# Forward transform of a spectral convolution: row products of two images by both parts, column products with block-diagonal matrices

**Profiler page.** How to read it: one execution, slowest core, us unless ns; L and a number is a source line. 1 busy time by engine, 2 the same in 40 slices (tenths; PEclk the granted TensorE clock), 3 DMA queues, 4 the chain that set the end, 5 groups by cost and what they waited for, 6 DMA issues and landing times.

```text
span 136.7 us, 4821 instructions
## 1 busy us (share of the span) xinstructions
PE 122.3 (89%) x2060; PEld 92.5 (68%) x2060; DVE 88.1 (64%) x201; ACT 70.6 (52%) x143; POOL 52.7 (39%) x44
## 2 busy tenths in 40 slices
PE   0699998999985979999999979989999999999970
PEld 0699998899974969999999969873322523333330
DVE  0068697879996853654467685999863799922340
ACT  0378448528975245533327766635998329312200
POOL 7993000009979999999800740221400000000000
PEclk9999999999999999999999999999999999999999
DMA  3999899999900037787877999888998849895577
GB/s 87 264 260 267 185 226 276 297 387 401 349 19 7 0 80 157 168 194 171 185 176 171 177 175 161 187 193 173 190 183 160 194 98 201 187 198 126 128 165 142
DMA packets 71892, 25.17 MB, mean 184 GB/s; under 512 B 67904, under 2 KB 68160, under 8 KB 71872
## 3 DMA queue, kind: packets, MB, share of 16 engines
q1 hardware_dynamic: 70784, 24.62, 78.2%
q10 hardware_dynamic: 1088, 0.26, 0.9%
HBM read 14.38 MB, written 4.19 MB: 136 GB/s over the span
## 4 chain that ended last, share of the span: by engine, by line
PE 87%; issue 4%; DVE 3%; DMA 2%; SPq 0%
PE slot L1054 27%; PE slot L883 14%; PE slot L967 11%; PE slot L982 8%; PE slot L942 6%; PE slot L956 5%; PE slot L909 3%; PE aggp L1012 3%; PE slot L905 3%; DMA x_buf<-x 2%; PE small L905 1%; PE aggp L905 1%; DVE kern L781 1%; PE aggp L942 1%; PE small L893 1%
## 5 line engine op out<-in xcount | busy, mean ns | idle before, releaser
L1054 PE MATMUL slot<-w_buf,conv_w 128*32 128x512 f32 (+1 forms) x136 | 31.8, 602 | 0.0
L1054 PE MATMUL slot<-y_buf,conv_w 128*32 128x512 f32 (+1 forms) x136 | 31.6, 602 | 0.0
L883 PE MATMUL slot<-cst,x_buf 128*64 128x64 f32 x512 | 18.8, 240 | 5.2 <-DMA x_buf<-x 4.7
L883 PEld LDWEIGHTS slot<-cst,x_buf 128*64 128x64 f32 x512 | 18.2, 154 | 5.5 <-issue 5.5
L1054 PEld LDWEIGHTS slot<-w_buf,conv_w 128*32 128x32 f32 x136 | 9.5, 109 | 11.2 <-issue 10.8
L822 DVE TENSOR_TENSOR bd_buf<-slot,q_buf 128x512 f32<-128x512 f32 (+1 forms) x17 | 11.0, 666 | 9.4 <-PE slot L1054 9.1
L982 PE MATMUL slot<-cst,t_buf 128*128 128x128 f32 x128 | 15.5, 278 | 0.8 <-issue 0.8
L442 POOL TENSOR_TENSOR x_buf<-y_buf 128x1024 f32<-128x1024 f32 x4 | 7.7, 1933 | 21.2 <-DVE y_buf L710 21.2
L982 PEld LDWEIGHTS slot<-cst,t_buf 128*128 128x128 f32 x128 | 14.7, 192 | 1.4 <-issue 1.2
L614 DVE TENSOR_REDUCE row_sq<-q_buf 128x16 f32<-128x1024 f32 (+1 forms) x9 | 9.8, 1096 | 8.0 <-ACT q_buf L460 7.9
L967 PE MATMUL slot<-cst,r_buf 128*64 128x128 f32 x256 | 14.6, 274 | 0.0
(11 more groups left out here) (128 smaller groups left out, 223.3 us busy)
## 6 DMA issues: line engine op xcount, KB each, us to landing
x_buf<-x SPq DMA_DIRECT2D x16, 256.0 KB, 4.2
w_buf<-w_modes SPq DMA_DIRECT2D x16, 256.0 KB, 5.4
x_buf<-x SPq DMA_DIRECT2D x32, 128.0 KB, 3.2
w_buf<-y_buf SPq DMA_DIRECT2D x16, 256.0 KB, 6.1
out<-bd_buf SPq DMA_DIRECT2D x28, 128.0 KB, 2.8
t_buf<-dft_w SPq DMA_DIRECT2D x4, 288.0 KB, 6.7
t_buf<-x_buf SPq DMA_DIRECT2D x8, 128.0 KB, 2.4
r_buf<-x_buf SPq DMA_DIRECT2D x8, 128.0 KB, 4.0
```

The costliest lines, as they stand in the source:

```text
L883: last = pe.matmul(ps[64 * ri:64 * ri + 64, col:col + 64], x_part(k)[:, i, q, :], const("fwd_h")[:, 64 * ri:64 * ri + 64], start=True, sto ...
L1054: last = pe.matmul(ps[32 * j:32 * j + 32, 32 * u0:32 * u1], cw[r][:, b, k, :], src, start=(k == terms[0][0]), stop=(k == terms[-1][0]))
```

**Old kernel.**

- runs: 139.13 us median of 3 (138.06 to 140.4)
- the profiled execution: 138.54 us
- its span, first to last instruction: 136.7 us
- mean granted TensorE clock: 0.998
- DVE, ACT and POOL busy: 88.1, 70.6 and 52.7 us
- instructions: 4821, of them 2060 MATMUL and 2060 LDWEIGHTS records

**Reference program.**

```python
def _L0_conv_ref(x, weight, fc_w, fc_b):          # x: (8, 32, 64, 64), normalised per channel
    x_ft = jnp.fft.rfftn(x, axes=(-2, -1))
    blk = jnp.einsum('bimn,hiomn->bhomn', x_ft[:, :, :32, :32], weight)
    ...                                            # zero-filled to (64, 33)
    xr = jnp.fft.irfftn(out_ft, s=(H, W), axes=(-2, -1))
    return jnp.einsum('bchw,oc->bohw', xr, fc_w) + fc_b
x = x + _L0_conv_ref(_gn(x), ...)
x = x + _L1_conv_ref(_gn(x), ...)   # 3x3 convolution, kernels from an attention over 16 kernels
```

**Modification.**

1. `fwd_h` is laid out anew, and `f1(k)` has 8 matmuls in place of 32: the stationary operand is one channel pair of both images (128 columns), the moving one the whole `fwd_h` (128 columns, both parts). PSUM partitions are now (image, column), no longer (part, column). Steps alternate between `slot[2]` and `slot[1]`, and wait only for the copies of step k-2. For k > 0 a step waits for both images' loads at its start.
2. `fwd_w` becomes two block-diagonal matrices `fwd_w0` and `fwd_w1` (128 columns). Every `f2_part` is two matmuls with 128 stationary and 128 moving columns, accumulated in PSUM.
3. `sums` runs twice in place of four times, three matmuls each; `pick` twice, on 192 columns in place of 96. The matrices of ones lie in `t_buf`; GpSimd writes seven in place of five.
4. TensorE's order is f1(0..3), pair(0,0), f1(4), sums(0), f1(5), pair(0,1), f1(6), f1(7), pair(0,2), sums(1), pair(0,3), pair(1,0..3), f2(2), and then the mix as before.
5. The loads of step 0 are split by channels, in four of 128 KB. The early constants are 449 columns in place of 225 (112 KB more).

```diff
-        slot_of.update({("f1", k): 2 for k in range(8)})
+        slot_of.update({("f1", k): 2 - k % 2 for k in range(8)})
...
             def f1(k):
 
                 ps = slot[slot_of["f1", k]]
+                for j in range(2):
+                    if k == 0:
+                        pe.wait_ge(xh_in[j], rows_landed(0))
+                    elif j == 0:
+                        pe.wait_ge(xh_in[2 * k], rows_landed(k))
+                        pe.wait_ge(xh_in[2 * k + 1], rows_landed(k))
+                    if k >= 2:
+                        pe.wait_ge((y_act, y_dve)[j], k - 1)
+                    for i in range(4):
+                        col = 512 * j + 128 * i
+                        last = pe.matmul(ps[:, col:col + 128], x_part(k)[:, 4 * j + i].rearrange("p q w -> p (q w)"),
+                                         const("fwd_h"), start=True, stop=True)
+                    last.then_inc(f1_done, 1)
+
+            def sums(t):
+
+                pe.wait_ge(y_act, 4 * t + 4)
+                pe.wait_ge(y_dve, 4 * t + 4)
                 for q in range(2):
-                    pe.wait_ge(xh_in[2 * k + q], 16)
-                    if k:
-                        pe.wait_ge((y_act, y_dve)[q], k)
-                    for i in range(8):
-                        col = 512 * q + 64 * i
-                        for ri in range(2):
-                            last = pe.matmul(ps[64 * ri:64 * ri + 64, col:col + 64], x_part(k)[:, i, q, :],
-                                             const("fwd_h")[:, 64 * ri:64 * ri + 64], start=True, stop=True)
-                    last.then_inc(f1_done, 1)
...
+                    pe.matmul(stat_bank[t][:, 64 * q:64 * q + 64], ones_q[q], y_rows[:, 2 * t:2 * t + 2, 0, :],
+                              start=True, stop=True)
...
-                for b in (2 * s, 2 * s + 1):
-                    col, f = 64 * b, 4 * ml
-                    if k >= 2:
-                        last = pe.matmul(ps[:, col:col + 64], y_rows[:, b, f:f + 4, :].rearrange("w g c -> w (g c)"),
-                                         const("fwd_w")[:, 0:64], start=True, stop=True)
-                        continue
-                    for h in range(2):
-                        last = pe.matmul(ps[64 * h:64 * h + 64, col:col + 64],
-                                         y_rows[:, b, f + 2 * h:f + 2 * h + 2, :].rearrange("w g c -> w (g c)"),
-                                         const("fwd_w")[:, 0:64], start=True, stop=True)
+                for z in range(2):
+                    f = 32 * z + 4 * ml
+                    last = pe.matmul(ps[:, 128 * s:128 * s + 128], y_rows[:, s, f:f + 4, :].rearrange("w g c -> w (g c)"),
+                                     const(f"fwd_w{z}"), start=z == 0, stop=z == 1)
...
             pe.wait_ge(fwd_h_in, 16)
-            for k in range(3):
+            for k in range(4):
                 f1(k)
             pe.wait_ge(fwd_w_in, 16)
-            pe.wait_ge(ones_ready, 5)
+            pair(0, 0)
+            f1(4)
+            pe.wait_ge(ones_ready, 7)
             sums(0)
-            pair(0, 0)
-            f1(3)
-            f1(4)
-            sums(1)
+            f1(5)
             pair(0, 1)
-            f1(5)
             f1(6)
             f1(7)
-            sums(2)
-            sums(3)
-            for k in range(2):
-                for s in range(2 - 2 * k, 4):
-                    pair(k, s)
+            pair(0, 2)
+            sums(1)
+            pair(0, 3)
+            for s in range(4):
+                pair(1, s)
```

More of the change, by code:

```diff
@@ L32 @@
 SIN60 = float(np.sqrt(3.0) / 2)
-CONSTS = ["fwd_h", "fwd_w", "pick", "inv_re", "inv_im", "inv_w", "mean_c", "eye", "spread"]
-EPS1 = 128 * CONSTS.index("pick") + 96
+CONSTS = ["fwd_h", "fwd_w0", "fwd_w1", "pick", "pick_sq", "inv_re", "inv_im", "inv_w", "mean_c", "eye", "spread"]
+EPS1 = 128 * CONSTS.index("pick") + 192
 LATE = 128 * CONSTS.index("inv_re")
@@ L62, in constants @@
             t = th * np.outer(h, 8 * mg + np.arange(8))
-            a[p, :, 0, p, :, mg] = np.cos(t)
-            a[p, :, 1, p, :, mg] = -np.sin(t)
+            a[p, :, p, 0, :, mg] = np.cos(t)
+            a[p, :, p, 1, :, mg] = -np.sin(t)
     put("fwd_h", a)
     t = th * np.outer(h, m)
[L67 to L70, removed]
+    for z, (fr, fi) in enumerate(((np.cos(t), -np.sin(t)), (np.sin(t), np.cos(t)))):
+        a = np.zeros((2, W, 2, 2, M1))
+        for q in range(2):
+            a[q, :, q, 0], a[q, :, q, 1] = fr, fi
+        put(f"fwd_w{z}", a)
     for name, (fr, fi) in (("inv_re", (np.cos, lambda t: -np.sin(t))), ("inv_im", (np.sin, np.cos))):
@@ L94, in constants @@
         out[32 * j:32 * j + 32, MASK4 + j] = 1
-    a = np.zeros((4, 32, 128))
+    a = np.zeros((4, 32, 256))
     for c in range(32):
-        a[:, c, [c, 32 + c, 64 + 2 * (c // 2), 65 + 2 * (c // 2)]] = 1 / NPIX
-    put("pick", a)
+        a[:, c, c:128:32] = 1 / NPIX
+        for s in range(2):
+            a[:, c, 128 + 32 * s + 2 * (c // 2):128 + 32 * s + 2 * (c // 2) + 2] = 1 / NPIX
+    put("pick", a[:, :, 0:128])
+    put("pick_sq", a[:, :, 128:256])
     out[:, EPS1] = EPS
@@ L292, in columns, with y_part @@
                     slot[slot_of["i1", k]][:, 512 * side:512 * side + 512].rearrange("p (c x h) -> p x h c", c=4, x=2))
[L294 to L298, removed]
+        def y_part(k, j):
+            c0 = 16 * (k % 2) + 8 * j
+            return (y_rows[:, k // 2, :, c0:c0 + 8],
+                    slot[slot_of["f1", k]][:, 512 * j:512 * j + 512].rearrange("p (c f) -> p f c", c=8))
         def load_rows(eng, k, q):
@@ L316, in _ @@
             sp.dma_start(cst[:, 0:128], consts[:, 0:128]).then_inc(fwd_h_in, 16)
-            for k in range(8):
+            for j in range(2):
+                for q in range(2):
+                    load_first_rows(sp, j, q)
+            for k in range(1, 8):
                 for q in range(2):
@@ L362, in _ @@
         def _(gp):
-            for n, (ap, value) in enumerate(((ones_re[:], 0.0), (ones_re[0:64], 1.0), (ones_par[:], 0.0),
+            for n, (ap, value) in enumerate(((ones_q[0], 0.0), (ones_q[0][0:64], 1.0), (ones_q[1], 0.0),
+                                             (ones_q[1][64:128], 1.0), (ones_par, 0.0),
                                              (ones_par[0:64, 0:128:2], 1.0), (ones_par[64:128, 1:128:2], 1.0))):
@@ L629, in _ @@
                 copy_y(k)
-                if k == 2:
+                if k == 4:
                     v.wait_ge(fwd_w_in, 16)
-                if k in (3, 5):
-                    pick(k // 2 - 1)
+                    pick(0)
             sum_squares(7, 0)
@@ L636, in _ @@
             copy_y(7)
-            pick(2)
-            pick(3)
+            pick(1)
             chain(nc.vector.tensor_tensor(tmp1, mean1, mean1, ALU.mult))
```

35 lines of the change are left out of this document (23 added, 12 removed).

**Outcome.** Faster: a run takes 1.3% less time than it did.

The changed kernel takes 136.29 us, median of 6 runs (135.84 to 136.63), beside 139.13 us of the kernel before (138.06 to 140.4, 6 runs). The ratio is 0.987, 95% interval 0.983 to 0.991: faster by 1.3%, clear of noise and less than 2%. The ratio leaves out executions of the kernel before that are more than 1.5% above its fastest, so it says less than the medians, which differ by 2.0%. The profiled execution took 136.2 us with a span of 134.3.

A forecast was written before the change was run, and what follows sets the result against it. TensorE was taken to bound the kernel, standing still at ends of instruction pages. Front +0.3 us and about 1.6 us less in the mix summed to -1.3 us, giving 137.4 us, range 134.8 to 139.3.

The forecast's parts named there:

- Rival 1: Mix: no holes left, pages perhaps fetched ahead; fc 3.6 us earlier, 135 us in all; chance 0.15.
- Front: TensorE up to the first mix: f1 -1.9, sums -1.0, columns +3.2, together +0.3 us, first mix at 34.45 us.
- the sums: Sums ahead of the mix: two calls of 0.8 us each in place of 2.5 us in all, -1.0 us.
- The term of the columns: f2 for k = 0, 1: 64 records at 115 ns, 7.4 us in place of 4.2, so +3.2 us.
- The term of f1: f1 rows: 17.2 us in place of 19.1, -1.9 us, mostly waits for copies and the hole at 22.93.
- margin: Loads of x delayed 0.5 us by larger constants: 0.4 us spare at f1(7), f1(3) as little; 0, up to +0.6 us.
- operand(0) forecast near 28.0: VectorE ahead of the mix: operand(0) starts 1.2 us earlier, worth nothing by itself since the mix waits for TensorE.
- size of the holes: Mix: TensorE's standstills at page ends sum to 2.2 us in place of 3.9, gaining about 1.6 us.
- The first hole of the forecast: Mix, 109 records in: next page there at 37.2 us, wanted at 36.4, a hole of 0.8 us.
- the last, 1.25: Late mix: page begun at 45.0 us wants its successor at 47.3, there at 48.55, a hole of 1.25 us.
- Rival 2: Mix: as many holes as before or late loads of x; mix gains 0 to 0.7, 138.3 to 139.3 us; chance 0.25.
- Rival 3: Column pairs: second matmul waits for the first's PSUM writes, +7.4 us, 144.6 us in all; chance 0.08 with smaller causes.

The follow-up runs named there:

- changed, shifted by 32: Changed kernel with 16 tiny matmuls (32 records) ahead of f1, so pages end 32 records earlier: 136.55 us, ratio 0.980 to the kernel before.
- two kernels in halves: Changed kernel with f1, or with f2(0..2), f1(6) and f1(7), in side-by-side half-width matmuls: 137.43 us (ratio 0.988) and 139.48 us (1.009).
- changed kernel shifted by 64: Changed kernel with 32 tiny matmuls ahead of f1, so pages end 64 records earlier: 136.95 us, ratio 0.989 to the kernel before.
- kernel with f2 in halves: Changed kernel with f2(0..2), f1(6) and f1(7) in side-by-side half-width matmuls, 256 instructions more: 139.48 us, ratio 1.009 to the kernel before.
- before, two slots: Kernel before with f1 alternating between slots 2 and 1, waiting for the copies of the step before last: 137.91 us, ratio 0.995.
- same kernel shifted: Kernel before with 16 tiny matmuls (32 records, 64 instructions) ahead of f1: 139.43 us, ratio 1.002.
- second series: Second of four measurement series, in which the unaltered kernel before had a median of 138.84 us.
- two small moves: Changed kernel with early constants loaded behind x for k = 2 and bias constants computed behind VectorE's last mix copy: 136.19 us, ratio 0.984.

**Why the prediction was right, and where it was not.**

It named 137.4 us and a range of 134.8 to 139.3; 136.29 lies inside, the direction was right, and a gain below 2% was the likeliest case. But 136.29 is about as far from 137.4 as from the 135 us of the first rival, and the prediction gave all times below 136.3 a chance of 0.25: the range holds because it was drawn around the rivals too.

- *Front.* Forecast +0.3 us, first mix at 34.45; measured -0.1, at 34.12. The columns and the sums were each 0.2 us cheaper than reckoned. The term of the columns holds: 112 ns a record at 128 moving columns, against 115. sums(1) took 0.83 us against 0.8 (sums(0) 0.61). f1 ended at 24.3 us, against 24.4 to 25. The term of f1 came out for another reason than I gave: the low rate ended about 2.7 us after the first matmul in place of 5.3, and the 1.2 us or so that this frees went into the wait for the loads of k = 2, whose margin I had put at f1(3) and f1(7). The second slot, to which I had given much of the 1.9 us, was worth 0.8 us in the kernel before and 0.2 in the changed one.
- *VectorE.* operand(0) forecast near 28.0, measured 27.88, and by itself worth nothing, as said. But the sum let fc start as soon as TensorE had ended the mix, and put VectorE's work behind f2(3,1) at nothing. It set the start of fc at 48.14 us: without its holes the mix took 13.9 us, where 16.8 - 3.9 = 12.9 had been counted. (0.3 of that 1.0 us lies in the first two calls of mix, spread over their records; why is not shown.)
- *The pages.* That TensorE stands still at page ends, on a grid of 126.5 records, was right. So was the transfer plus some 1.35 us before a page is usable (1.22 to 1.61 us in the holes of the experiments). The **failed step is the size of the holes**: 2.2 us forecast, 0.2 measured. I took 2.5 us from the beginning of a page to the packet of the next, under load, and 1.1 in quiet. In the changed kernel it was about 0.9 us at the page begun at 31.4, under full load, and even ahead of the page's beginning at 44.0. I had counted from when TensorE *executes* a page's first record, and put the longer delays down to load alone. That requests run ahead of execution is shown: a page's successor came before its first record ran in several traces, the most by 1.15 us (changed, shifted by 32: the packet at 50.61, the record, in fc, at 51.76). That slow code ahead of the mix is what brings its pages in time rests on the two kernels in halves (0.8 against 3.0 us) and on full-width f2 in the kernel before. It fits requests that in slow code are ahead by more time, but the pages of f1 and the one at 24 us in the changed kernel shifted by 64 (its successor's packet only at 30.3) don't follow it, so as a rule this is not shown. The first hole of the forecast, 0.8 us, fell away with the 2.5 us; the last, 1.25, with a packet that came with its page's first record and not 1.1 us later.
- *Sum.* -1.3 us forecast; at fc it was -2.85, in the span -2.45, over the medians -2.8, by the ratio -1.8.
- *Rivals.* Rival 1 (no holes) had the holes right and 135 us, 1.3 below the measured time; its mix of 12.9 us lacks above all the wait for VectorE, and the measured 14.0 lies about as far from it as from the forecast's 15.25. Its reason, pages fetched in stock, falls: the packets come one for each page begun, and one more page of instructions in f1 leaves the mix at 14.3 us. Rival 2 (as many holes) did not occur; the kernel with f2 in halves comes nearest. Rival 3 (accumulation stalls) did not occur: 112 ns a record. (Its price for 141.9 us, 43 ns a pair, was reckoned wrong: 4.5 us over 64 pairs are 70 ns.)
- *The skill's rule.* The Trainium skill, page "Runtime: NRT & Kernel Launch", section "Instruction fetch mechanics", calls the crossing of a 16 KiB boundary mostly hidden. That holds where a page lasts long: in the convolution, where 163 records take 18.5 us, the chain shows no idle piece. In the mixes here, at 2.3 us a page, single crossings cost up to 2.1 us and others next to nothing.
- *A step that was not asked.* I added the front's terms to the mix's as if they were independent. They aren't: full-width columns lost 2.3 us in front and gained 0.45 at fc, and five matmuls ahead of f1 in the kernel before lost 1.25 in front and nothing at fc.

**What to carry to other kernels.**

Count the instructions as well as the time of a stage: where 256 of TensorE's last less than about 3.5 us (the 3.55 us that a page needs by the prediction's rows), look for idle time inside a run of matmuls without a wait, at equal distances in records, and price a change of matmul shape by the instructions that it saves too. A slower, wider form with fewer instructions just ahead of a dense stage can be free, and one with more instructions at equal matmul time can cost 2%. And don't carry a gain ahead of such a stage through it: find what sets the stage's end, here a late page in the kernel before and VectorE in the changed one.

**What the runs showed of the hardware that I had not expected.**

- A standstill of some 2 us for a late page can be followed by 3 us at the lower clock: granted clock 0.50 behind a hole of 2.12 us, 16 records in 3.68 us in place of 2.05. It also happened behind a hole of 1.86 us (before, two slots), and did not behind 1.92 us in the profiled execution of the kernel before nor behind 1.85 us in the same kernel shifted. It may be part of the scatter of the kernel before: in the second series its five executions above 140 us had mean granted clocks of 0.970 to 0.988, the others 0.988 or more.
- The low rate of the first matmuls lasted 2.7 us in the changed kernel, 5.3 in the kernel before and 5.9 in the changed one with two small moves, while the granted clock in the trace reads 1.00 (4.2 to 6.8 us of the changed kernel): the mean record of f1 takes 424 ns in the stretch from 4 to 7 us of the changed kernel and 279 in 8 to 14 (groups by line and shape):

```profile
L903 PE MATMUL slot<-cst,x_buf 128*128 128x128 f32 x13 | 3.0, 424 | 4.2 <-DMA x_buf<-x 4.2
...
L903 PE MATMUL slot<-cst,x_buf 128*128 128x128 f32 x44 | 5.4, 279 | 1.3 <-DMA x_buf<-x 1.3
```
